# Graph network, layer two: one own row of every second block goes to VectorE

## The edit

In blocks of even number VectorE writes own row 7 into the bank, as scale * max(x, mean), which is relu(scale * x + shift) - shift; ScalarE leaves that row out. VectorE's second output half is split: three rows as before, and row 7 as (bank + shift) + x. The new row is written two blocks ahead, behind the output of the bank's last use; ScalarE's start of such a block and TensorE's wait for it (`own_row`).

```diff
+    def by_vector(off):
+
+        return off % VECTOR_EVERY == 0
...
+                    if l == 1 and by_vector(off):
+                        act.wait_ge(own_row, vector_blocks(turn, off))
...
+                    elif r == VECTOR_ROW and by_vector(off):
+                        continue
...
-                    if r == BT - 1 or r == rows[-1] and r >= BT:
+                    if r == BT - 1 - (l == 1 and by_vector(off)) or r == rows[-1] and r >= BT:
...
+                    if by_vector(off):
+                        pe.wait_ge(own_row, vector_blocks(turn, off))
...
+            def vector_row(turn, off):
+
+                i, s, _ = place(1, turn, off)
+                r = VECTOR_ROW
+                if not first(i, HR[1]):
+                    dve.wait_ge(y_ready, i - HR[1] + 1)
+                elif i == 2:
+                    dve.wait_ge(s_open, 1)
+                dve.wait_ge(norm_ready[1], lots(turn, off))
+                V.tensor_scalar(outs1[off % HR[1]][r % 2][:, P * (r // 2):P * (r // 2) + P], row(1, s, r),
+                                ST[:, s, r, 1:2], scale[:, s, r:r + 1], ALU.max, ALU.mult).then_inc(own_row, 1)
...
-                last = V.scalar_tensor_tensor(made(1, y)[:, g:BT:2, :], outs1[y][g][:, :].rearrange("p (a b) -> p a b", a=GT),
-                                              0.0, own(1, s)[:, g:BT:2, 0:D], ALU.max, ALU.add)
+                whole = GT - (g == 1 and by_vector(off))
+                last = V.scalar_tensor_tensor(
+                    made(1, y)[:, g:2 * whole:2, :], outs1[y][g][:, 0:P * whole].rearrange("p (a b) -> p a b", a=whole),
+                    0.0, own(1, s)[:, g:2 * whole:2, 0:D], ALU.max, ALU.add)
+                if whole < GT:
+                    r = VECTOR_ROW
+                    last = V.scalar_tensor_tensor(made(1, y)[:, r, :], outs1[y][g][:, P * whole:], shift[:, s, r:r + 1],
+                                                  row(1, s, r), ALU.add, ALU.add)
...
                 if there(1, turn, off - 2):
                     finish1(turn, off - 2, 1)
+                if there(1, turn, off + 2) and by_vector(off + 2):
+                    vector_row(turn, off + 2)
```

More of the change, by code:

```diff
@@ L52 @@
 POOL_EVERY = 4
+VECTOR_EVERY = 2
+VECTOR_ROW = 7
 FIRST_LOADS = 4
@@ L143, in by_pool, with vector_blocks @@
         return int(off % POOL_EVERY == POOL_EVERY - 1)
+    def by_vector(off):
+        return off % VECTOR_EVERY == 0
+    def vector_blocks(turn, off):
+        return turn * (RING[1] // VECTOR_EVERY) + off // VECTOR_EVERY + 1
     def own_rows(i):
@@ L449, in gnn @@
         agg_ready = sem("aggregate_ready")
+        own_row = sem("own_row_by_vector_ready")
         s_runs = sem("link_counts_ready")
@@ L1538, in start1 @@
                 params(0)
+                vector_row(0, 0)
                 select(1, 0, 0)
```

## The computation

```python
h = jnp.maximum(_layernorm(x, axis=-1), 0.0)
x = x + _L1_gnn_ref(h, edge_index)

def _L1_gnn_ref(x, edge_index):
    ...
    norm = deg_inv_sqrt[src] * deg_inv_sqrt[dst]
    msgs = x[src] * norm[:, None]
    out = jax.ops.segment_sum(msgs, dst, num_segments=n)
    return jax.nn.relu(out)
```

## The kernel as it stood

| | before |
|---|---|
| median of 3 runs | 1127.87 us (1126.21 to 1128.88) |
| profiled execution, its time | 1127.65 us |
| profiled execution, span | 1125.8 us |
| busy over the span: ScalarE | 1032.7 us (92%) |
| VectorE | 1023.5 us (91%) |
| TensorE | 824.4 us (73%) |
| GpSimd | 737.5 us (66%) |

### Its profile

One profiled execution on the slowest core, in us unless ns is written; L12 is line 12 of the kernel. 1 busy time (PEld: TensorE's weight loads), 2 busy tenths in 40 slices (PEclk: granted clock), 3 DMA queues, 4 the chain that ended last, 5 costly groups with the idle time before them and its releaser, 6 DMA issues.

```text
span 1125.8 us, 31513 instructions
## 1 busy us (share of the span) xinstructions
PE 824.4 (73%) x10292; PEld 744.2 (66%) x10292; DVE 1023.5 (91%) x2880; ACT 1032.7 (92%) x2694; POOL 737.5 (66%) x900
## 2 busy tenths in 40 slices
PE   2489999999999999999999994444544543443435
PEld 1378889898988898898899983343533533433434
DVE  7899999999999999999998877799999999999995
ACT  1689999999999999999899984899999999999995
POOL 3756666666666666666565415777777777777773
PEclk7699999999999999999999997555555555656655
DMA  4436666666666666666666464599999999999994
GB/s 128 164 113 185 217 187 216 193 203 200 214 196 196 210 184 221 197 211 190 195 190 193 158 246 130 176 302 293 307 298 296 301 305 293 297 308 285 304 309 158
DMA packets 77803, 252.45 MB, mean 224 GB/s; under 512 B 16226, under 2 KB 17620, under 8 KB 77684
## 3 DMA queue, kind: packets, MB, share of 16 engines
q1 hardware_dynamic: 58420, 210.46, 55.4%
q0 software_dynamic: 19264, 40.48, 14.9%
HBM read 146.50 MB, written 104.37 MB: 223 GB/s over the span
## 4 chain that ended last, share of the span: by engine, by line
DVE 39%; ACT 30%; PE 16%; issue 9%; POOL 4%; DMA 0%; ACTq 0%; DVEq 0%; POOLq 0%; SPq 0%
DVE ST L1369 12%; ACT p_T L784 10%; ACT p_O L784 10%; ACT work L784 9%; DVE area L1441 8%; DVE p_O L1432 6%; PE p_O L941 5%; PE p_O L951 4%; DVE work L1402 3%; POOL X L680 3%; PE p_T L902 2%; PE p_T L921 2%; DVE wd L1164 2%; PE p_T L877 1%; DVE codes L1162 1%
## 5 line engine op out<-in xcount | busy, mean ns | idle before, releaser
L784 ACT ACTIVATE work<-X,shift,scale 128x128 f32<-128x128 f32 x1245 | 510.8, 491 | 1.9 <-DVE shift L1416 1.6
L1369 DVE BATCH_NORM_STATS2 ST<-X 128x6 f32<-128x256 f32 x1082 | 374.9, 414 | 10.2 <-DMA X<-x_table,IDX 8.1
L680 POOL DMA_INDIRECT X<-x_table,IDX x294 | 283.2, 963 | 115.1 <-issue 75.4
L680 POOL DMA_INDIRECT X<-in_x,IDX x294 | 289.7, 985 | 92.5 <-issue 69.1
L1007 PE MATMUL p_T<-work 32*128 32x128 f32 x1536 | 147.6, 431 | 184.6 <-ACT p_O L784 85.6
L1007 PEld LDWEIGHTS p_T<-work 32*128 32x128 f32 x1536 | 128.5, 320 | 196.4 <-issue 165.2
L941 PE MATMUL p_O<-wnT,area 128*128 128x128 f32 x1568 | 220.0, 284 | 14.2 <-DVE area L1441 12.2
L951 PE MATMUL p_O<-wsT,area 128*128 128x128 f32 x1568 | 208.3, 276 | 0.0
L941 PEld LDWEIGHTS p_O<-wnT,area 128*128 128x128 f32 x1568 | 191.5, 192 | 21.3 <-DVE area L1441 16.4
L951 PEld LDWEIGHTS p_O<-wsT,area 128*128 128x128 f32 x1568 | 192.0, 193 | 0.2 <-issue 0.2
L1007 PE MATMUL p_O<-work 32*128 32x128 f32 x1600 | 145.4, 401 | 38.6 <-ACT work L784 31.5
(11 more groups left out here) (164 smaller groups left out, 910.2 us busy)
## 6 DMA issues: line engine op xcount, KB each, us to landing
x_table<-area SPq DMA_DIRECT2D x98, 528.0 KB
X<-x_table SPq DMA_DIRECT2D x98, 528.0 KB, 5.8
X<-in_x SPq DMA_DIRECT2D x98, 512.0 KB, 4.1
out_x<-area SPq DMA_DIRECT2D x97, 512.0 KB, 7.3
X<-in_x,IDX POOLq DMA_INDIRECT x294
X<-x_table,IDX POOLq DMA_INDIRECT x294
out_x<-area SPq DMA_DIRECT2D x2, 256.0 KB
es<-in_src SPq DMA_DIRECT2D x1, 488.5 KB, 4.6
```

The lines of the kernel that those rows point to most:

```text
L680: nc.gpsimd.indirect_dma_start(got(s)[:, k, 0:w], None, table, bass.IndirectOffsetOnAxis(ap=IDX[:, s, k:k + 1], axis=0)).then_inc(gathered ...
L784: last = nc.scalar.activation(o, row(l, s, r), ACT.Relu, bias=shift[:, s, r:r + 1], scale=scale[:, s, r:r + 1])
L1369: last = V.bn_stats(ST[:, s, r:r + 2, :].rearrange("p r k -> p (r k)"), of)
```

## Forecast, written ahead of the run

The prediction took GpSimd to set the pace in layer two, with only its short wait on ScalarE to save: 1127.9 less 2 to 3 us gave 1125.3 us, expected between 1121.5 and 1129.5 us.

## Measured

The edit cost 1.1% of the run time.

The kernel became slower by about 1%: 1139.30 us (1138.66 to 1140.85, 5 runs) against 1127.90 us (1126.21 to 1128.88, 5 runs), a ratio of 1.0106 with a 95% interval of 1.0092 to 1.0119. The profiled execution after has a span of 1137.3 us. Layer one is untouched, and the loss is in layer two: one of GpSimd's index copies near its start begins at 761.54 us before and at 761.52 after, the nineteenth after it at 1083.48 and at 1094.47.

What follows compares the result with a forecast made beforehand.

Steps and rivals of the forecast that it cites:

- ScalarE gets 4.6% free: Layer two, ScalarE: dropping two rows per four blocks saves 0.78 of 16.9 us, 4.6%.
- the 17 that the prediction gives: Layer two: the us gained if ScalarE alone set the pace over its 400 us or so.
- GpSimd will not follow and sets the pace: Layer two: GpSimd's gaps are nearly all issue, so it limits the gain to 2 to 3 us.
- a tenth of a microsecond that ScalarE's speed would save: Gap behind GpSimd's row, 0.40 against 0.31 us on average: the wait per four blocks that ScalarE can shorten.
- VectorE's work fits, barely: Layer two: VectorE's added 0.9 us per four blocks fits into its 1.4 us of idle time.
- The slow way that was named: VectorE's TensorE waits cannot be filled, late output delays ScalarE's next bank: 0.2 us per four blocks, 1132 us; slower 0.20.
- the slack between VectorE's output and ScalarE's next start: Layer two: 0.83 us from VectorE's output end to ScalarE's start, said to shrink and not vanish.

## Afterwards

### Why the prediction was wrong

The main cause: the longer output and the new row put VectorE's selection matrix, an operation with both inputs in SBUF, on top of two operations of GpSimd, which then waited for it: the copy of the next four blocks' gather indices and the one gathered row that GpSimd does per four blocks. GpSimd, which issues back to back, took 0.65 us more for these two per four blocks (copy 203 to 555 ns, row 702 to 999 ns), and four blocks went from 16.97 to 17.52 us. The kernel went from 1127.90 to 1139.30 us. With the change kept and only the matrix moved 0.6 us earlier, the copy was back at 203 ns and the kernel took 1129.81 us, against 1127.05 for the kernel before in the same set of runs; with the matrix moved 0.6 us later in the kernel before, without any of the change, it took 1139.85 us.

**ScalarE gets 4.6% free: right, and worth nothing.** The prediction took 0.78 us off ScalarE's four blocks. Its busy time fell from 100.00 to 94.79 of 100 us, and it waited instead. (4.6% of 400 us are 18 us and not the 17 that the prediction gives; the forecast does not use them.)

**GpSimd will not follow and sets the pace: right.** The step that failed comes next: the prediction treated GpSimd's 16.9 us per four blocks as a constant, but for a tenth of a microsecond that ScalarE's speed would save, 2 to 3 us in all. Both parts were wrong. The saving does not exist: in the changed kernel with the matrix moved earlier ScalarE is idle 4% of the time, and the gap behind GpSimd's row is still 0.40 and 0.52 us in turn, as in the kernel before, now put down to nothing but issue; four blocks take 17.09 us and not less than the 16.97 of before.

```profile
907.09 1.03 POOL L691 DMA_INDIRECT X<-x_table,IDX  x1 [0.40 <-issue]
```

So GpSimd was already at its own limit in the kernel before, level with ScalarE. And its operations are no constant: the index copy takes 0.20 us beside VectorE's output and 0.57 beside its selection matrix, and nothing in the prediction asked what would come to stand beside them. The row's 0.71 us in the kernel before was already such a meeting; free of the matrix, with the matrix moved later, it takes 0.45 us.

**VectorE's work fits, barely: right in kind, a little small in size.** Forecast were 0.45 us per even block, measured 0.57. The run that kept all of this work and moved the matrix earlier bounds what it costs by itself: the kernel was 0.25% slower than before, and GpSimd's longer gathers (977 ns against 964) account for that. With the change kept and GpSimd's row given to ScalarE, VectorE carried the work at 99% busy, and the kernel took 1118.67 us.

**The slow way that was named: wrong mechanism.** It was that VectorE's waits for TensorE could not be filled and a late output would hold up ScalarE. The prediction also held that the slack between VectorE's output and ScalarE's next start would shrink and not vanish. Once in four blocks it did vanish: ScalarE waited for the new row for 7.6 us in 320, in 18 places. But these waits follow from GpSimd's pace: with the same work and the matrix moved earlier they fall to 0.3 us, and with GpSimd's row given to ScalarE there are none. The chain reads so, in the kernel after:

```profile
893.45 0.54 POOL L656 TENSOR_SCALAR work<-work 128x128 f32<-128x128 f32 x1 [0.20 <-POOL work L652]
...
894.32 2.09 PE L1024 MATMUL p_T<-work 32*128 32x128 f32 x32 [6.03 <-ACT work L799]
...
896.56 0.69 DVE L1491 SCALAR_TENSOR_TENSOR area<-p_T,X 128x512 f32<-128x512 f32 x1 [0.86 <-PE p_T L1024]
...
899.06 0.41 DVE L1476 TENSOR_SCALAR p_T<-X,ST,scale 128x128 f32<-128x128 f32 x1
...
899.59 2.77 ACT L799 ACTIVATE p_T<-X,shift,scale 128x128 f32<-128x128 f32 x7 [0.52 <-DVE p_T L1476]
```

GpSimd's row ends at 893.99, TensorE starts 0.33 us later, VectorE's output waits for TensorE, and ScalarE for VectorE's new row. The profile names ScalarE as the one that TensorE waited for, since its event, of the next block, came last; ScalarE's part of this block had ended at 890.36 (two rows begun at 889.50, of 0.86 us), and in 8 other periods the profile names GpSimd's row. In the kernel before, TensorE also starts 0.33 us behind GpSimd's row (906.13 and 906.46). VectorE waits for TensorE in this way once in four blocks (14.5 us in 18 places), and that puts it in a fixed place against GpSimd: so the matrix meets GpSimd in every period. This last step is read from the chain; no run took the wait away alone.

### What to carry to other kernels

An engine that issues back to back can set the pace at a busy share of 78%, as GpSimd did here beside two engines at 95%: add up its sequence with the gaps, and look at whether a gap changes when the engine named as its cause becomes faster. Before VectorE is given work in a kernel where GpSimd is near its limit, look at what GpSimd does beside each VectorE operation with two SBUF inputs: a shift of half a microsecond can cost more than the work that was moved. Where two engines are locked together in a loop, the order of two operations is a thing to tune; here it was worth 12.8 us of 1127 by itself.

### What the runs showed of the hardware

GpSimd's operations that read SBUF waited for the end of VectorE's TENSOR_TENSOR with both inputs in SBUF, and not for the output with an input in PSUM: the index copy took 0.57 us beside the one and 0.20 us beside the other. In the kernel after, copies began 0.06 to 0.33 us into a matrix (19 of them), and each ended 0.04 to 0.06 us behind it. The Trainium skill, page "SBUF — State Buffer", section "Who interferes with whom", says that a VectorE instruction with two SBUF inputs contends with a GpSimd instruction that reads SBUF, because the second input comes through a shared read interface; these rows agree.

GpSimd's row, on record as begun 0.13 us ahead of the matrix (909.82 against 909.95), still ended behind it. The same page of the Trainium skill, section "SBUF: two separate sides", says that whichever of the two starts first holds the shared ports for its whole instruction. These rows agree only if GpSimd's recorded start is ahead of its first read, which no run here tells.

A gather was not immune. Those that began in the first 0.4 us of a matrix ended about 0.81 us behind its end, wherever that was, and so took longer the earlier they began:

| kernel | begun after the matrix's start | length | ended behind the matrix |
|---|---|---|---|
| GpSimd's row given to ScalarE | 0.03 us (890.32, 890.29) | 1.47 us | 0.81 us |
| matrix moved earlier | 0.26 us (901.55, 901.29) | 1.18 us | 0.81 us |
| before | 0.43 us (901.13, 900.70) | 1.01 us | 0.81 us |

Beside no matrix a gather takes 0.94 us, and one that began 0.27 us ahead of a matrix (897.10 against 897.37 us, in the kernel after) took 0.94 too. At the border the recorded starts do not decide: begun 0.02 us ahead of a matrix, one took 1.45 us (905.86, with the matrix moved later) and one 0.94 (898.59, with GpSimd's row given to ScalarE). That the start of a gather reads SBUF and waits is inferred from these lengths. No experiment took it by itself.
